# Attention on one core: TensorE's loops over pairs written out, the causal mask moved to GpSimd behind the exponential

### What does this kernel compute?

```python
logits = jnp.einsum('bhqd,bhkd->bhqk', q, k) * scale
causal_mask = jnp.triu(jnp.ones((T, T), dtype=bool), k=1)
neg = -jnp.finfo(logits.dtype).max
logits = jnp.where(causal_mask, neg, logits)
attn = _softmax(logits, axis=-1)
out = jnp.einsum('bhqk,bhkd->bhqd', attn, v)
```

### Which lines change?

TensorE goes through all 32 pairs of both attentions in straight-line code, and `weigh` of a pair's last key tile stands behind the first scores of the next pair. In the causal attention `scores` has no mask matmuls; GpSimd sets the future positions of each diagonal tile of `Pr` (two heads, 128 by 128 each) to 0 by a select, once that key tile's exponentials are done, and `weigh` waits for it. `maxima` keeps its mask. GpSimd's loop over pairs is written out for the causal attention only; ScalarE, VectorE and SyncE keep their loops.

```diff
--- before.py
+++ after.py
@@ -281,6 +281,7 @@
                 s.t_ready = signal(f"{name}_t_ready", s.n_blocks, RING * s.n_blocks)
                 s.exp_done = signal(f"{name}_exp_done", s.n_blocks, 4)
                 s.pv_done = signal(f"{name}_pv_done", TB, 4)
+                s.cleared = signal(f"{name}_cleared", TB) if causal else None
                 s.ctx_evac = signal(f"{name}_ctx_evac", 1, RING)
                 s.ctx_stored = [signal(f"{name}_ctx_stored{u}", 4 * 16, 16) for u in range(2)]
                 s.den_in = signal(f"{name}_den_in", 16)
@@ -563,9 +564,33 @@
                     pool.wait_ge(at.den_rec.handle, at.den_rec.at(it, 1))
                     pool.dma_start(spread(at.rden[heads(it)]), rec[:]).then_inc(at.rec_stored.handle, 16)
 
+                def clear_future(p, kt):
+
+                    n = at.width[kt][0]
+                    pool.wait_ge(at.exp_done.handle, at.exp_done.at(p, sum(map(len, at.steps[:kt + 1]))))
+                    c = kt % 2 * n[0]
+                    d = by_head(Pr[kt % 4])[:, :, c:c + P]
+                    pool.affine_select(d, d, pattern=[[0, 2], [1, P]], compare_op=ALU.is_ge, fill=0.0, base=0,
+                                       channel_multiplier=-1).then_inc(at.cleared.handle, 1)
+
                 def group(it, first=False, last=False):
                     for u in range(RING):
                         p = it * RING + u
+                        if at.causal:
+                            for kt in range(TB):
+                                if kt == 1 and p + 1 < PAIRS:
+                                    split_maxima(p + 1, (u + 1) % 2)
+                                if kt == 2 and p:
+                                    if not last:
+                                        stage(it + 1, (u - 1) % RING) if u else stage(it, RING - 1)
+                                    elif u == 0:
+                                        stage(it, RING - 1)
+                                if kt == 4 and u == 3 and not first:
+                                    reciprocals_out(it - 1)
+                                if kt == 4 and u == 1 and not first:
+                                    sums_in(it - 1)
+                                clear_future(p, kt)
+                            continue
                         if not (last and u == RING - 1):
                             split_maxima(p + 1, (u + 1) % 2)
                         if u == 2 and not first:
@@ -578,10 +603,14 @@
                 for u in range(RING):
                     stage(0, u)
                 split_maxima(0, 0)
-                group(0, first=True)
-                with pool.Fori(1, PAIRS // RING - 1) as it:
-                    group(it)
-                group(PAIRS // RING - 1, last=True)
+                if at.causal:
+                    for it in range(PAIRS // RING):
+                        group(it, it == 0, it == PAIRS // RING - 1)
+                else:
+                    group(0, first=True)
+                    with pool.Fori(1, PAIRS // RING - 1) as it:
+                        group(it)
+                    group(PAIRS // RING - 1, last=True)
                 sums_in(PAIRS // RING - 1)
                 reciprocals_out(PAIRS // RING - 1)
 
@@ -1127,10 +1156,7 @@
                     rows = slice(HP * a, HP * a + HR + 3)
                     q = Qop[u][rows, :].rearrange("p (j q i) -> p q j i", q=2, i=P)[:, par, j0[par]:4, :]
                     c = 0 if par == pars[0] else n[pars[0]]
-                    diag = at.causal and 2 * j0[par] + par == kt
-                    last = pe.matmul(at.bank[e][:, c:c + n[par]], Kop[u][rows, tok(kt)], q, start=True, stop=not diag)
-                    if diag:
-                        last = masked(at.bank[e][:, c:c + P], M_KQ, a)
+                    last = pe.matmul(at.bank[e][:, c:c + n[par]], Kop[u][rows, tok(kt)], q, start=True, stop=True)
                     if par == pars[-1]:
                         last.then_inc(at.t_ready.handle, 1)
 
@@ -1138,6 +1164,8 @@
 
                     if half == 0:
                         pe.wait_ge(at.exp_done.handle, at.exp_done.at(p, sum(map(len, at.steps[:kt + 1]))))
+                        if at.causal:
+                            pe.wait_ge(at.cleared.handle, at.cleared.at(p, kt + 1))
                         if kt == 0:
                             pe.wait_ge(at.v_staged.handle, at.v_staged.at(p, 1))
                             pe.wait_ge(at.ctx_evac.handle, at.ctx_evac.at(p, 0))
@@ -1163,29 +1191,34 @@
                         if ahead is not None:
                             maxima(*ahead, kt, a, half)
 
-                def pair(it, u, ahead, ahead_next, last):
-
-                    p = it * RING + u
-                    later = lambda n: (it + (u + n) // RING, (u + n) % RING)
-                    second = later(2) if ahead else None
-                    third = later(3) if ahead_next else None
+                def pair(p):
+
+                    u = p % RING
+                    ahead = (p + 2) // RING, (p + 2) % RING
+                    if p + 2 >= PAIRS:
+                        ahead = None
+                    last = p == PAIRS - 1
                     for kt in range(TB):
                         if kt:
-                            side_by_side(p, u, kt, 0, second, last)
+                            side_by_side(p, u, kt, 0, ahead, last)
                             weigh(p, u, kt - 1, 0)
-                        side_by_side(p, u, kt, 1, second, last)
+                        elif p:
+                            weigh(p - 1, (u - 1) % RING, TB - 1, 0)
+                        side_by_side(p, u, kt, 1, ahead, last)
                         if kt:
                             weigh(p, u, kt - 1, 1)
+                        elif p:
+                            weigh(p - 1, (u - 1) % RING, TB - 1, 1)
                         if kt == TURN and not last:
                             turn_maxima(p + 1, (u + 1) % 2, at.exp_done.at(p, at.before[None] + 1))
-                    if third is not None:
-                        s = at.loaded[third[1]]
-                        pe.wait_ge(s.handle, s.at(third[0], 16 * LOADS))
+                    third = (p + 3) // RING, (p + 3) % RING
+                    if p + 3 < PAIRS:
+                        pe.wait_ge(at.loaded[third[1]].handle, at.loaded[third[1]].at(third[0], 16 * LOADS))
+                    else:
+                        third = None
                     if not last:
                         pe.wait_ge(at.mrow_ready.handle, at.mrow_ready.at(p + 1, 32))
                         side_by_side(p + 1, (u + 1) % RING, 0, 0, third)
-                    weigh(p, u, TB - 1, 0)
-                    weigh(p, u, TB - 1, 1)
 
                 for u in range(2):
                     s = at.loaded[u]
@@ -1200,11 +1233,10 @@
                 pe.wait_ge(at.loaded[2].handle, at.loaded[2].at(0, 16 * LOADS))
                 pe.wait_ge(at.mrow_ready.handle, at.mrow_ready.at(0, 32))
                 side_by_side(0, 0, 0, 0, (0, 2))
-                with pe.Fori(0, PAIRS // RING - 1) as it:
-                    for u in range(RING):
-                        pair(it, u, True, True, False)
-                for u in range(RING):
-                    pair(PAIRS // RING - 1, u, u < 2, u < 1, u == RING - 1)
+                for p in range(PAIRS):
+                    pair(p)
+                weigh(PAIRS - 1, RING - 1, TB - 1, 0)
+                weigh(PAIRS - 1, RING - 1, TB - 1, 1)
 
 
             with pe.Fori(0, ROUNDS) as it:
```

### What does the profiler show before the change?

How to read it: one execution, slowest core, us unless ns; L and a number is a source line. 1 busy time by engine, 2 the same in 40 slices (tenths; PEclk the granted TensorE clock), 3 DMA queues, 4 the chain that set the end, 5 groups by cost and what they waited for, 6 DMA issues and landing times.

```text
span 1915.8 us, 43755 instructions
## 1 busy us (share of the span) xinstructions
PE 1555.1 (81%) x14368; PEld 640.0 (33%) x14376; DVE 1344.5 (70%) x1884; ACT 1162.8 (61%) x2355; POOL 170.5 (9%) x416
## 2 busy tenths in 40 slices
PE   3588988898999489747975699999999999975655
PEld 2344444444444244334432122222222222213332
DVE  3656767676674344664456798999989989907776
ACT  4346767676676232243223398898988989973444
POOL 4300000000010000020001000000000000000000
PEclk9669989899897679977996699999999999997878
DMA  4421111111110300032003111111101101021000
GB/s 109 144 46 35 33 33 32 35 30 34 28 39 11 92 1 1 1 47 54 0 0 45 23 30 25 29 27 24 32 25 30 26 24 32 15 51 45 10 12 22
DMA packets 104540, 63.63 MB, mean 33 GB/s; under 512 B 69600, under 2 KB 85168, under 8 KB 104336
## 3 DMA queue, kind: packets, MB, share of 16 engines
q1 hardware_dynamic: 100976, 57.46, 12.6%
q0 software_dynamic: 1616, 1.89, 0.4%
q10 hardware_dynamic: 1744, 1.45, 0.3%
HBM read 40.03 MB, written 19.92 MB: 31 GB/s over the span
## 4 chain that ended last, share of the span: by engine, by line
PE 62%; DVE 13%; SPq 9%; issue 7%; ACT 5%; DMA 3%; ACTq 1%; DVEq 0%; POOL 0%; POOLq 0%
PE bank L1153 21%; PE bank L1131 18%; PE bank L1280 3%; PE wide L1266 3%; SPq L443 3%; PE bank L1266 3%; SPq L404 3%; DVE negm L898 3%; PE wide L1099 2%; ACT Pr L677 2%; SPq L402 2%; DVE st L815 2%; DVE qk L881 2%; PE wide L1046 2%; DMA Qop<-mst 1%
## 5 line engine op out<-in xcount | busy, mean ns | idle before, releaser
L898 DVE TENSOR_REDUCE negm<-wide 128x1 f32<-128x1024 f32 (+3 forms) x896 | 952.7, 1104 | 201.5 <-PE wide L1080 145.6
L677 ACT ACTIVATE Pr<-bank 128x512 f32<-128x512 f32 (+3 forms) x1792 | 883.3, 552 | 219.3 <-PE bank L1080 106.4
L1131 PE MATMUL bank<-Qop,Kop 51*128 51x512 bf16 (+3 forms) x1984 | 572.7, 357 | 71.8 <-issue 44.1
L1099 PE MATMUL wide<-Kop,Qop 48*128 48x512 bf16 (+3 forms) x1792 | 553.9, 386 | 49.1 <-DVE negm L898 40.9
L1153 PE MATMUL bank<-Pr,Vop 128*32 128x256 f32 (+1 forms) x6912 | 563.5, 390 | 6.7 <-ACT Pr L677 4.5
L1131 PEld LDWEIGHTS bank<-Qop,Kop 51*128 51x128 bf16 x1984 | 146.6, 95 | 426.2 <-ACT Pr L677 312.1
L1153 PEld LDWEIGHTS bank<-Pr,Vop 128*32 128x32 f32 x6912 | 146.5, 110 | 245.5 <-issue 129.2
L1099 PEld LDWEIGHTS wide<-Kop,Qop 48*128 48x128 bf16 x1792 | 126.6, 95 | 106.3 <-DVE negm L898 80.9
L1046 PE MATMUL wide<-ident,xn 128*128 128x128 f32 x128 | 30.3, 422 | 107.7 <-DVE xn L833 107.7
L1080 PE MATMUL bank<-masks,identb 64*128 64x128 bf16 (+1 forms) x512 | 105.6, 214 | 0.0
L1080 PE MATMUL wide<-masks,identb 64*128 64x128 bf16 (+1 forms) x512 | 105.2, 214 | 0.0
(11 more groups left out here) (212 smaller groups left out, 1590.8 us busy)
## 6 DMA issues: line engine op xcount, KB each, us to landing
ctxT<-cst SPq DMA_DIRECT2D x256, 18.0 KB
scr_0q<-parts SPq DMA_DIRECT2D x4, 768.0 KB, 4.0
scr_0k<-parts SPq DMA_DIRECT2D x4, 768.0 KB, 5.3
Qop<-scr_0q SPq DMA_DIRECT2D x64, 48.0 KB
Kop<-scr_0k SPq DMA_DIRECT2D x64, 48.0 KB
scr_1q<-parts SPq DMA_DIRECT2D x64, 48.0 KB, 2.3
scr_1k<-parts SPq DMA_DIRECT2D x64, 48.0 KB, 2.3
Qop<-scr_1q SPq DMA_DIRECT2D x64, 48.0 KB
```

The lines of the kernel that those rows point to most:

```text
L677: act.activation(by_head(Pr[kt % 4])[:, a, c:c + n], at.bank[e][:, 0:n], ACT.Exp)\
L898: dve.tensor_reduce(negm[u % 2][:, heads[0]:heads[-1] + 1, qt], src, AX.X, ALU.max, negate=True)\
L1099: last = pe.matmul(w[:, 0:m], Qop[u][rows, tok(qt)], Kop[u][rows, c:c + m], start=True, stop=not diag)
L1131: last = pe.matmul(at.bank[e][:, c:c + n[par]], Kop[u][rows, tok(kt)], q, start=True, stop=not diag)
```

### What were the times without the change?

| | |
|---|---|
| median of 3 runs | 1913.63 us (1911.79 to 1918.27) |
| profiled execution | 1917.38 us, span 1915.8 us |
| TensorE busy | 1555.1 us (81%) |
| VectorE / ScalarE / GpSimd busy | 1344.5 / 1162.8 / 170.5 us |
| causal attention, stretch 160 to 650 us: TensorE, VectorE, ScalarE, GpSimd busy | 437.82, 316.03, 331.18, 38.76 us; granted clock 0.89 |
| full attention, stretch 1100 to 1700 us: the same | 569.75, 540.39, 541.67, 40.85 us; granted clock 0.97 |

### What was predicted before the run?

TensorE was taken to bound both attentions, with VectorE and ScalarE close behind. From 1913.6 us, 42 off for loops, 5 off for the mask and 15 on for GpSimd gave about 1882 us, range 1840 to 1935.

### Faster or slower?

The edit cost 5.2% of the run time.

The changed kernel took 2013.08 us (median), the kernel before 1915.95 us in the same comparison: ratio 1.052, 95% interval 1.0474 to 1.0567. It is 97 us slower. The profiled execution has a span of 2014.0 us.

The account below looks back on a forecast made before the run.

Parts of the forecast that it names:

- 42 us off for the loops: TensorE's loop turns in both attentions: writing them out saves a bit over half of at most 77 us.
- 5 us off for the dropped mask matmuls: Causal scores: dropping their mask matmuls saves little, 5 us, as they run side by side with those of the maxima.
- 15 us on for the wait on GpSimd: Causal weighing: 0.1 us uncovered for each of 8 tiles and 32 pairs, less what the pair's end already loses.
- most of that hides: Causal weighing: most of the select's 0.6 to 0.8 us hides under the previous weighing and the next scores.
- The upper bound of 77 us: TensorE's loops: seven turns in each attention, 77 us in all at most.
- the 5.5 us that I had read for one: One turn of TensorE's loop costs 5.5 us: half the gap, the rest the lowered clock behind it.
- The way to the other side: Causal attention: select near 1 us, TensorE stalls 0.4 us at most of 256 tiles, 90 us; end near 1950 us.

### Why was the prediction wrong?

I forecast 1882 us, from 42 us off for the loops, 5 us off for the dropped mask matmuls, and 15 us on for the wait on GpSimd. The change took 2013.08 us, against 1915.95 us before. "Late" in the table is the weighing of a pair's last key tile behind the first scores of the next pair, "early" its place at the end of its own pair; the last row comes from the first comparison, the others from one made later, where the kernel before took 1917.87 us. By medians:

| loops of TensorE written out | weighing | mask | us |
|---|---|---|---|
| no | early | TensorE | 1917.87 |
| yes | early | TensorE | 1879.87 |
| yes | early | GpSimd | 1935.46 |
| yes | late | TensorE | 1960.04 |
| yes | late | GpSimd | 2013.08 |

- **The main cause was a term that the sum did not have: the late weighing.** To write out the loops, the change also moved the weighing of a pair's last key tile behind the first scores of the next pair. That alone cost 1960.04 - 1879.87 = 80 us. ScalarE works in order: between the exponentials of two pairs it copies the finished context out of PSUM, and with the late weighing it stands 0.75 to 0.86 us ahead of each copy in the full attention (0.08 to 0.18 us with the early one) while no exponential frees a score bank, and TensorE then waits for ScalarE. In the full attention this made 52 us (598.0 to 649.7 us), in three pieces: an ordinary pair went from 18.5 to 19.2 us, 16 us in 23 pairs; the six pairs with a turn of ScalarE's loop took 10 us more; and the last two pairs ran almost wholly at 1.2 GHz and took 26 us more than at 2.4 GHz, though TensorE was busy all but 0.7 us of the 58 us looked at in the changed kernel. Why the clock fell just there is open: the same wait stood in the pairs ahead at full clock. The causal attention took the other 27 us (468.7 to 496.0 us), with the granted clock at 0.91 in place of 0.95. With one more exponential put ahead of that copy, and the late weighing left as it was, the kernel went from 1960.04 to 1888.06 us, and the last two pairs were back at 2.4 GHz. I had the move in front of me in the diff and read it as part of writing out the loop.
- **The wait on GpSimd was the right mechanism, mis-sized.** I took 0.1 us uncovered per tile, less what a pair's end already loses: 15 us. With the mask on GpSimd and the weighing early the kernel took 1935.46 us, 56 us more than with the mask on TensorE. That includes the saving from the dropped matmuls and whatever GpSimd's own written-out loop does, which no run isolates. The hand-over itself was shorter than I had allowed: 0.57 us from the end of the exponential to TensorE, of that 0.41 us the select, where I had 0.6 to 0.8 us. What failed was "most of that hides": for late key tiles the wait stands ahead of the next scores, although the first half of their weighing has no matmul, and those scores feed the next exponentials, so the delay comes back each tile. With the waits of tiles 4 to 7 moved behind those scores the kernel took 1914.74 us, 21 us less; the other 35 us weren't taken apart.
- **The mask matmuls.** That dropping them saves little, 5 us, was read from their start, 0.01 us apart from those of the maxima. TensorE's loss of 1024 matmuls gave no gain that shows: the causal attention, from its first to its last copy, took 51 us more with the mask on GpSimd (520.1 against 468.7 us).
- **The loops.** The 42 us were right in size: writing out TensorE's alone gave 38 us (1917.87 to 1879.87 us; by the interval, 17 to 53 us). Part of that was luck. I took a bit over half of an upper bound, as ScalarE's own turn would keep the rest, and made no difference between the attentions. In the full attention ScalarE's turn took over the gap (its own idle 1.96 to 2.21 us) and kept most of it: only 9 of 607 us went. In the causal attention ScalarE has slack, its turn was covered, and 33 of 502 us went. The upper bound of 77 us was miscounted: a loop of seven turns jumps back six times, the trace has six gaps in each attention, and twelve turns, at the 5.5 us that I had read for one, are 66 us. With ScalarE's loop written out too the kernel took 1849.37 us, 68.5 us off. The gaps of the full attention, 2.65 to 3.24 us on TensorE in the kernel before, were gone then: no idle time of TensorE there was above 0.67 us. The Trainium skill, page "Runtime: NRT & Kernel Launch", section "Instruction fetch mechanics", says that a taken branch to a target outside the instruction window stalls the engine for a fetch. The traces agree: in the kernel before a DMA packet of 16384 bytes in the instruction queue q8 starts at 1161.20, with one such gap, and another at 1241.42, 0.04 us into the next; writing out TensorE's loop took q8 from 141 to 107 packets, and writing out ScalarE's took the instruction queue q14 from 63 to 46.
- **The way to the other side.** As the way in which the change could end slower I named a select near 1 us, and 1950 us. The select took 0.406 us. The direction came true by another mechanism.

So the main cause is the late weighing, 80 us, and the second the mask on GpSimd, 56 us. The two hardly overlap: together, less the 38 us of the loops, they make 98 us; the change measured 97 us.

### What carries over to other kernels?

When a producer's last piece is moved behind the consumer's next work, look for the third engine that waits in order for it: the copy out of PSUM stood between two exponentials, and 0.67 us more of waiting there cost every pair of the full attention as much. Price each moved line of a diff by itself, also one that looks like housekeeping. Before unrolling one engine's loop, ask which other engine turns its own loop at the same place and whether it has slack; and put a wait behind all work that doesn't need it, above all where the guarded work is empty.

### What did the runs show of the hardware that was not expected?

- A low clock can outlast its cause. After a wait of 0.89 us in the second-to-last pair of the full attention the granted clock was 0.50 for the remaining 58 us, with TensorE busy 28.00 of 28.00 and 29.33 of 30.00 us. It happened in both kernels in which the late weighing held up ScalarE's copy by 0.75 us or more, and in none of the other six. The same wait in the pairs ahead left the clock at 1.00, and the other stretches at 1.2 GHz in the full attention of these traces lasted 10.3 us at most. The Trainium skill, page "TensorE: Matmul & The Clock Gate", section "A second HAM failure mode: psum-queue depth-cycling", tells of a kernel in which "the PE micro-idles between MM groups frequently enough that HAM oscillates" (PE is TensorE, HAM the block that gates its clock). The trace agrees only in part: the fall came behind a wait of under a microsecond, but it was one fall with no return under full load, and why it came there and stayed was not settled.
- A gap of one engine's loop turn can hide another's. TensorE and ScalarE turned at the same pair, with gaps of 2.65 to 3.24 us and, once TensorE's was gone, 1.96 to 2.21 us; writing out TensorE's loop gave 9 us in the full attention, and writing out ScalarE's 25 us more (598.0 to 573.3 us). VectorE, still looped, showed no idle above 0.1 us there.
- GpSimd's select of 128 by 256 fp32 took 0.406 us, started 0.06 us after the exponential it waited for, and TensorE went on 0.10 us after it.
